# Attention and mixture-of-experts layer on eight cores: products at the quads' ends moved, causal masks of two quads added by VectorE, loads in longer runs

## The chip, the cores and the metric

The kernel runs on all 8 cores of one Trainium2 chip, one launch. Every core does the same program on its own tokens. The metric is the device time in microseconds of the slowest core.

## The reference

One transformer layer on x of shape (2, 1024, 128), float32:

```python
# attention: one shared key/value head of 64, 16 query heads of 64, a null key ahead of the keys
q  = (layernorm(x) @ Wq) as 16 heads, times 64 ** -0.5
kv = concat(null_kv, layernorm(x) @ Wkv)             # keys and values are the same
sim = einsum('bhid,bjd->bhij', q, kv), causal mask, softmax over j
out = einsum('bhij,bjd->bhid', attn, kv) @ Wout
x  = x + layernorm(out)
# feed-forward: gate of 8 experts, the best 2 weighted, each silu(t@w1)*(t@w3)@w2 with 352
# hidden units, and a shared expert with 192
x  = x + layernorm(moe(layernorm(x)) + shared(layernorm(x)))
```

## The kernel before, in words

**Split over cores.** Four cores share one batch entry; core c takes every fourth token as its 256 own tokens (queries, experts) and makes the keys of all 1024 tokens itself. There are no messages between cores.

**Precision.** Products in fp32r are made of a high and a low part: a value is rounded by ScalarE (`*_hi`), and VectorE or POOL subtracts to get `*_lo`; three products (hi*hi, lo*hi, hi*lo) or two stand for one.

**Start.** SP loads the keys' tokens in three parts (`keys_loaded[0..2]`: tiles 0-1, 2-3, 4-7), then `wide_f` (identity, key weights, gate), `wq`, masks, the first expert weights, own tokens, `wout`, and so on. VectorE makes statistics (L1267), normalises six of the eight tiles (L1288, `norm_done`), ScalarE two. TensorE meanwhile makes products of no use, `keep_warm` (L950), 24 of them, then transposes the eight tiles (L960), makes keys (L965, rounded by ScalarE in L631) and the first quad's queries (L779).

**Quads and steps.** The 16 heads are taken as 4 quads of 4 heads. A quad has steps; a step is one or two key tiles kb against the tokens that may see them (`ORDER` for quads 1 and 2, five steps of at most 1024 columns; `BLOCKED` for quads 0 and 3, six steps). For each step:
- TensorE makes the scores in PSUM, `score(s)`: for each tile a high part (L837, `k_hi` by `q_split`) and a low part (L841, `k_lo` by `q_hi`, whose rows also bring in the subtracted maxima), then for each tile the causal mask by a product of the identity with `maskt` (L865, 128 columns, bf16), then in some steps the edge keys (L869 to L871).
- ScalarE makes the exponential (L662 into `psums` for tile 0, L669 into `probs` for the others). There are two score buffers, so score(s) waits for the exponential of s-2.
- TensorE makes `weigh(s)` (L893, and L900 for edges): values by probabilities into `o_ps`. The first of a quad waits until ScalarE has copied the last quad's heads away (L601).
- POOL adds the probabilities up in `psums` (L419).

In the first score of a quad (`pos == 0`) all high parts come first, then the wait for `q_moved` (a copy of the queries by DMA) and for `rows_ready`, then the low parts.

**Beside it, the next quad.** The row maxima of quad q+1 are made while quad q runs: 14 units (`maximum_unit`, L794; VectorE reduces each, masked ones in L1188 and others in L1192), then the whole maxima (L1199, `m_ready`), their turn by TensorE (`turn_maxima`, L802), and VectorE's spreading of them into rows of `q_hi` (L1213, two halves, `rows_ready`). Also `queries(q+2)` (L779; ScalarE rounds, L579; VectorE takes the low part, L1177) and `denominators(q-1)` (L808, of the sums; VectorE transposes, inverts, transposes and scales: `normalize`, L1221 to L1237). All these use the three banks of `misc` in the order of `uses`; `take(use)` waits until the bank's use three before is read.

`FILL` (quads 1 and 2) and `FIRST_FILL` (quad 0) say which of these stand at which position of a quad. TensorE's order is written out: behind score(s+1) come the first two of the position's fills, the weigh steps of `WEIGH_AT[pos]` and the other fills. At the last step of a quad the fills come first, then the next quad's first score, then the weigh steps. VectorE's order is the fills' order, but for `den`, which goes to the end of the quad, with everything that normalises (in quad 0 `low_queries` goes there instead). VectorE also makes two sums at the start of quad 1 (L1314, L1316).

**After the quads.** The projection, the layer norms, the gate, 24 pieces of hidden units (L1098 up, L545 POOL's scaling by the gate, down) and the end.

## Time and profile before

| what | value |
|---|---|
| median of 3 runs | 127.59 us (127.52 to 129.07) |
| the profiled execution | 128.82 us, its slowest core's span 127.0 us |
| spans of the cores 0 to 7 | 123.1, 127.0, 125.1, 126.2, 125.2, 123.3, 123.0, 126.4 us |
| busy in the span of core 1 | PE 117.0 (92%), VectorE 91.0, POOL 79.9, ScalarE 77.6, weight loads 83.9 us |
| chain that ended last | PE 60%, POOL 11%, DVE 9%, issue 7%, DMA 5% |

The span runs from the first to the last instruction of the slowest core. PE is TensorE, PEld its weight loads, DVE VectorE, ACT ScalarE, SP the engine that issues the loads. In a timeline a row has the start and the length of one group of like instructions in us, engine, line, operation, what it writes and reads, the count, and in brackets the idle time before it and what ended that. In busy time by windows a row has the stretch, its length, and the busy us of PE, PEld, DVE, ACT and POOL with the number of instructions, then the granted clock of TensorE as a share of 2.4 GHz, the DMA engines' mean busy share and GB/s. In groups by form a row has the count, the busy us and mean ns of one, and the idle time before. Rows are of core 1, the slowest, where no other core is named.

### The profile page before, as it was taken

Reading aid. Unit: us, or ns where it says so; the run is one execution under the profiler, and the core shown is the slowest. Engines: PE = TensorE matmul, PEld = TensorE weight load, DVE = VectorE, ACT = ScalarE, POOL = GpSimd, SP = SyncE. Lnnn points to the kernel's source line nnn. Section 1 sums busy time; section 2 is a strip of 40 time slices with the busy share of each in tenths; the row PEclk is TensorE's granted clock in tenths of the full one; section 3 lists DMA queues with packets and bytes.
Section 4 is the critical chain, followed back from the end, with each engine's and each line's share of the span. In section 5 each row is a group of like instructions: output and inputs, shape, how many; then the busy total and the mean of one; then the engine's idle time right before and its main releaser. Section 6 shows DMA issues by size and latency. Waiting matters only on the chain.

```text
span 127.0 us, 2343 instructions; the slowest of 8 cores (123.0 to 127.0 us)
## 1 busy us (share of the span) xinstructions
PE 117.0 (92%) x788; PEld 83.9 (66%) x788; DVE 91.0 (72%) x251; ACT 77.6 (61%) x166; POOL 79.9 (63%) x82
## 2 busy tenths in 40 slices
PE   6995999899999999999999999999989999999960
PEld 2333656767775675546754665879489999988950
DVE  5528588576869868793838994786548488999923
ACT  4017894757559647236685426164859899965681
POOL 6003691097998899990999629149090699957800
PEclk9999997799999999999999999999999999999998
DMA  3899999728404070210000000000000000000001
GB/s 77 174 219 276 251 212 320 212 48 209 104 0 121 8 203 1 45 40 0 5 0 0 0 0 0 8 0 0 0 5 0 0 0 0 5 3 0 0 0 41
DMA packets 6703, 8.21 MB, mean 65 GB/s; under 512 B 412, under 2 KB 5596, under 8 KB 6692
## 3 DMA queue, kind: packets, MB, share of 16 engines
q1 hardware_dynamic: 6692, 8.07, 25.6%
q8 instruction: 6, 0.10, 0.3%
q14 instruction: 5, 0.04, 0.1%
HBM read 7.15 MB, written 0.13 MB: 57 GB/s over the span
## 4 chain that ended last, share of the span: by engine, by line
PE 60%; POOL 11%; DVE 9%; issue 7%; DMA 5%; ACT 4%; POOLq 1%; SPq 1%; DVEq 0%
PE o_ps L893 11%; POOL probs L545 11%; PE misc L794 9%; PE scores L841 8%; PE scores L837 7%; DMA xk_sb<-x_keys 5%; PE scores L1098 4%; PE misc L893 3%; PE misc L808 2%; DVE q_hi L1213 2%; PE misc L779 2%; PE scores L865 2%; PE misc L941 2%; DVE misc L1188 2%; PE scores L950 1%
## 5 line engine op out<-in xcount | busy, mean ns | idle before, releaser
L419 POOL TENSOR_TENSOR psums<-psums,probs 128x512 f32<-128x512 f32 (+6 forms) x27 | 29.9, 1108 | 9.8 <-ACT probs L669 3.5
L669 ACT ACTIVATE probs<-scores 128x512 f32<-128x512 f32 (+3 forms) x20 | 15.3, 768 | 14.7 <-PE scores L865 7.8
L545 POOL TENSOR_TENSOR probs<-probs,comb_wide 128x256 f32<-128x256 f32 x22 | 18.5, 873 | 6.6 <-ACT comb_wide L740 4.5
L1188 DVE CUSTOM_DVE_ANT_0 misc<-misc,wideb_sb 128x258 f32<-128x258 f32 (+2 forms) x32 | 14.6, 470 | 9.3 <-PE misc L794 9.2
L480 POOL TENSOR_TENSOR wu_lo<-wu_raw,wu_hi 128x752 fp32r<-128x752 f32 x8 | 14.3, 1787 | 4.4 <-ACT wu_hi L584 4.4
L837 PE MATMUL scores<-q_split,keys_both 128*128 128x512 f32 (+3 forms) x48 | 16.5, 376 | 0.0
L841 PE MATMUL scores<-q_hi,keys_both 128*128 128x512 f32 (+3 forms) x48 | 15.7, 368 | 0.7 <-DVE q_hi L1213 0.6
L1404 DVE TENSOR_TENSOR q_split<-probs,q_hi 128x256 fp32r<-128x256 f32 (+1 forms) x24 | 14.9, 643 | 1.2 <-ACT q_hi L728 1.2
L1192 DVE TENSOR_REDUCE m_part<-misc 128x1 f32<-128x384 f32 (+2 forms) x24 | 12.9, 552 | 1.0 <-PE misc L794 0.9
L794 PE MATMUL misc<-keys_both,q_split 128*128 128x258 f32 (+5 forms) x42 | 11.6, 362 | 0.6 <-DVE m_part L1188 0.6
L893 PE MATMUL o_ps<-probs,v_sb 128*64 128x256 f32 (+6 forms) x108 | 12.0, 352 | 0.0
L662 ACT ACTIVATE psums<-scores 128x512 f32<-128x512 f32 (+1 forms) x6 | 4.4, 740 | 11.6 <-PE scores L865 7.4
L728 ACT ACTIVATE q_hi<-probs 128x256 fp32r<-128x256 f32 (+1 forms) x24 | 9.6, 418 | 3.0 <-POOL probs L545 2.9
L841 PEld LDWEIGHTS scores<-q_hi,keys_both 128*128 128x128 f32 x48 | 9.4, 200 | 3.1 <-issue 1.6
L837 PEld LDWEIGHTS scores<-q_split,keys_both 128*128 128x128 f32 x48 | 9.1, 197 | 2.0 <-issue 0.8
L1098 PE MATMUL scores<-xo_hi,wu_hi 128*128 128x256 f32 (+1 forms) x46 | 9.6, 290 | 0.8 <-DVE probs L1398 0.4
L1398 DVE TENSOR_TENSOR probs<-xk_sb,scores 128x256 f32<-128x256 f32 (+1 forms) x23 | 9.2, 410 | 1.4 <-ACT xk_sb L717 1.4
L950 PE MATMUL misc<-key_scale 128*128 128x512 bf16 x27 | 9.1, 508 | 1.0 <-POOL eps_sb L469 1.0
L893 PEld LDWEIGHTS o_ps<-probs,v_sb 128*64 128x64 f32 x108 | 6.5, 136 | 4.7 <-issue 2.9
L794 PEld LDWEIGHTS misc<-keys_both,q_split 128*128 128x128 f32 x42 | 6.6, 189 | 4.3 <-issue 2.4
L717 ACT ACTIVATE xk_sb<-scores 128x256 f32<-128x256 f32 (+1 forms) x23 | 8.6, 381 | 1.1 <-DVE probs L1398 0.8
L1098 PE MATMUL scores<-xo_hi,wu_lo 128*128 128x256 f32 (+1 forms) x46 | 9.1, 279 | 0.0
(195 smaller groups left out, 261.8 us busy)
## 6 DMA issues: line engine op xcount, KB each, us to landing
wu_raw<-w_up SPq DMA_DIRECT2D x8, 376.0 KB, 6.7
q_hi<-q_split SPq DMA_DIRECT2D x3, 256.0 KB, 4.7
wout_sb<-wout SPq DMA_DIRECT2D x1, 512.0 KB, 10.5
heads_out<-select SPq DMA_DIRECT2D x1, 504.0 KB
psums<-wq SPq DMA_DIRECT2D x1, 384.0 KB, 7.6
xk_sb<-x_keys SPq DMA_DIRECT2D x2, 128.0 KB, 3.0
xk_sb<-x_keys SPq DMA_DIRECT2D x1, 256.0 KB, 6.8
wideb_sb<-wide_b SPq DMA_DIRECT2D x1, 168.5 KB, 6.5
```

The source lines that it names most:

```text
L419: eng.tensor_tensor(acc, acc, probs[:, step_no[s] % NPB, off:off + w], ALU.add).then_inc(summed, 1)
L480: pool.tensor_tensor(wu_lo[:, :, chunk(c)], wu_raw[:, c % NRAW, :, :], wu_hi[:, :, chunk(c)].bitcast(F32), ALU.subtract).then_inc(up_low, 1)
L545: pool.tensor_tensor(hidden[0:rows, i % NH, :], hidden[0:rows, i % NH, :], comb_wide[0:rows, gate, :], ALU.mult).then_inc(scaled, 1)
L669: done = act.activation(probs[:, step_no[s] % NPB, 0:total(parts) - first], step_cols(s)[:, first:total(parts)], ACT.Exp)
L794: mm = pe.matmul(bank[:, 0:n], queries_now[:, g * P:(g + 1) * P], k_hi[:, c0:c0 + n], start=True, stop=True)
L837: pe.matmul(dst, k_hi[:, kb * P:(kb + 1) * P], q_split[:, q % QB, cols], start=first, stop=False, skip_group_check=True)
L841: return pe.matmul(dst, k_lo[:, kb * P:(kb + 1) * P], q_hi[:, par, cols], start=False, stop=True, skip_group_check=True)
L893: mm = pe.matmul(bank[odd * DH:(odd + 1) * DH, dst], v_sb[:, kb, :], parity_of(src, odd), start=kb == 0 and (t0 == 0 or q == QUADS - 1), s ...
L1098: mm = pe.matmul(up_bank(i)[0:rows, m, :], weights[:, m, c0:c0 + rows], tokens[:], start=m == 0 and weights is wu_hi and tokens is xo_hi, ...
L1188: dve.tensor_tensor_reduce(out=bank, in0=bank, in1=maskn[:, 3 * P + 2 - n:], scale=1.0, scalar=LOWEST, op0=ALU.add, op1=ALU.max, accum_out ...
L1192: dve.tensor_reduce(part, bank, AX_X, ALU.max).then_inc(unit_max, 1)
L1404: dve.tensor_tensor(hidden_lo[0:rows, i % NHS, :], hidden[0:rows, i % NH, :], hidden_hi[0:rows, i % NHS, :].bitcast(F32), ALU.subtract).th ...
```

## The change

The change has these parts:
- **Products at the quads' ends.** The first score of the next quad takes a function `meanwhile` and calls it between its high and its low parts; in it stand the last position's fills and weigh steps. The turn of the maxima goes from position 3 to position 4, the last.
- **Masks.** For quads 1 and 2 the mask products are left out (`masked_by_dve`), and VectorE adds `maskt` to the 128 columns in PSUM (`causal`, one addition for each tile, 8 in a quad); ScalarE waits for it ahead of the exponential.
- **Denominators** of the last quad go from position 3 to position 0, and VectorE's transposition of them there (`turn_quad`), while the rest of the normalisation stays at the quad's end.
- **Warm-up.** 16 products, then 0, 4 and 8 behind each part of the keys' tokens; three single ones behind maxima 4, 7 and 8 of quad 0; weigh(0) goes ahead of the last maximum of quad 0.
- **Loads.** The host lays the keys' tokens, own tokens, `wout` and `w2` out so that a partition's tiles are contiguous: the same bytes to the same places, in longer runs.
- POOL's low part of the key weights waits for all six normalisations of VectorE instead of three.

```diff
-    WARM = (24, 3, 3, 8)
-    FILL = {0: ["max"] * 4, 1: ["max"] * 4 + ["q"], 2: ["max"] * 5, 3: ["max", "den", "mt"], 4: []}
+    WARM = (16, 3, 3, 8)
+    WARM_LOADED, WARM_UNITS = (0, 4, 8), (4, 7, 8)
+    FILL = {0: ["max", "max", "den", "max", "max", "max"], 1: ["max"] * 3 + ["q"], 2: ["max"] * 5, 3: ["max"], 4: ["mt"]}
+    def masked_by_dve(s):
+        return sum(t0 == GQ * kb for kb, t0, _ in steps[s][1]) if 0 < steps[s][0] < QUADS - 1 else 0
...
-                sp.dma_start(xk_sb[:, t0:t1, :], x_keys[t0 * P:t1 * P, :].rearrange("(t p) d -> p t d", p=P)
+                sp.dma_start(xk_sb[:, t0:t1, :], x_keys[:, t0 * D:t1 * D].rearrange("p (t d) -> p t d", d=D)
...
-                    sp.dma_start(x_sb[:], x_own.rearrange("(t p) d -> p t d", p=P)).then_inc(own_loaded, 16)
-                    sp.dma_start(wout_sb[:], wout.rearrange("(p k) n -> k p n", k=P)).then_inc(wout_loaded, 16)
+                    sp.dma_start(x_sb[:], x_own.rearrange("p (t d) -> p t d", d=D)).then_inc(own_loaded, 16)
+                    sp.dma_start(wout_sb[:], wout.rearrange("k (p n) -> k p n", n=D)).then_inc(wout_loaded, 16)
...
-            pool.wait_ge(norm_done, len(tiles_of("dve")) // 2)
+            pool.wait_ge(norm_done, len(tiles_of("dve")))
             low(1, wkv_lo[:], wkv_raw, wkv_hi[:])
-            pool.wait_ge(norm_done, len(tiles_of("dve")))
...
                 act.wait_ge(scores_ready, s + 1)
+                if masked_by_dve(s):
+                    act.wait_ge(causal_added, sum(map(masked_by_dve, range(s + 1))))
...
-            def score(s):
+            def score(s, meanwhile=None):
...
                     for part in made:
                         high(*part)
+                    if meanwhile:
+                        meanwhile()
                     if q == 0:
                         pe.wait_ge(kv_low, 1 if pos == 0 else 2)
                     else:
...
-                    if masked:
+                    if masked and not masked_by_dve(s):
...
             keep_warm(WARM[0], misc[:, MB - 1, :])
+            for loaded, n in zip(keys_loaded, WARM_LOADED):
+                pe.wait_ge(loaded, 16)
+                keep_warm(n, misc[:, MB - 1, :])
...
             for i in range(U):
+                if i == U - 1:
+                    weigh(0)
                 maximum_unit(0, i)
...
+                if i in WARM_UNITS:
+                    keep_warm(1, scores[:, 0, 1, :])
...
-            weigh(0)
             weigh(1)
...
-                if last:
-                    make(q, pos, slice(None))
-                if s + 1 < S and s + 1 >= BLOCK_STEPS:
-                    score(s + 1)
-                if not last:
+                def weigh_steps():
+                    for n in WEIGH_AT[pos] if 0 < q < QUADS - 1 else (pos,):
+                        if BLOCK_STEPS <= start[q] + n < S - 1:
+                            weigh(start[q] + n)
+
+                def end_of_quad():
+                    make(q, pos, slice(None))
+                    weigh_steps()
+
+                if last and s + 1 < S:
+                    score(s + 1, end_of_quad)
+                elif not last:
+                    if s + 1 >= BLOCK_STEPS:
+                        score(s + 1)
                     make(q, pos, slice(0, 2))
-                for n in WEIGH_AT[pos] if 0 < q < QUADS - 1 else (pos,):
-                    if BLOCK_STEPS <= start[q] + n < S - 1:
-                        weigh(start[q] + n)
-                if not last:
+                    weigh_steps()
                     make(q, pos, slice(2, None))
...
+            def causal(s):
+                if masked_by_dve(s):
+                    dve.wait_ge(scores_ready, s + 1)
+                at = 0
+                for kb, t0, t1 in steps[s][1] if masked_by_dve(s) else ():
+                    scored = step_cols(s)[:, at:at + P]
+                    dve.tensor_tensor(scored, scored, maskt, ALU.add).then_inc(causal_added, 1)
+                    at += QH * (t1 - t0)
...
+                behind = []
+                for pos, made in sorted(fill_of(q).items()):
+                    last = pos == start[q + 1] - start[q] - 1
+                    if not last:
+                        causal(start[q] + pos + 1)
+                    for kind, of, i in made:
+                        if kind == "q" and q == 0:
+                            behind.append(of)
+                        elif kind == "q":
+                            low_queries(of)
+                        elif kind == "max":
+                            maxima(of, i)
+                            if i == U - 1:
+                                whole_maxima(of)
+                        elif kind == "mt":
+                            for half in range(2):
+                                spread_rows(of, half)
+                        elif kind == "den":
+                            turn_quad(of)
+                    if last:
+                        causal(start[q + 1])
+                for of in behind:
+                    low_queries(of)
+                if q:
+                    normalize_quad(q - 1)
```

## Rows read from the trace of the kernel before

**Rows 1.** The spans of the cores and their mean granted clock.
```profile
core 1: 127.0 us, clock 0.984
...
core 5: 123.3 us, clock 0.998
```

**Rows 2.** The chain that ended last, core 1 (start us, us, what).
```profile
1.74 6.81 DMA xk_sb<-x_keys
```

**Rows 3.** Timeline, core 5, start (start us, us, engine line op out<-in xcount).
```profile
0.97 8.22 PE L950 MATMUL misc<-key_scale 128*128 128x512 bf16 x24 [0.97 <-POOL eps_sb L469]
...
5.54 0.84 DVE L1267 BATCH_NORM_STATS2 stats<-xk_sb 128x6 f32<-128x128 f32 x4
...
6.87 1.82 PEld L950 LDWEIGHTS misc<-key_scale 128*128 128x128 bf16 x9 [0.22 <-issue]
...
9.03 1.04 PE L960 MATMUL scores<-wide_sb,xn 128*128 128x128 f32 x8
...
11.97 0.60 ACT L631 ACTIVATE keys_both<-scores 128x512 fp32r<-128x512 f32 x1 [0.31 <-PE scores L965]
```

**Rows 4.** Timeline, core 1, start.
```profile
14.14 0.60 ACT L631 ACTIVATE keys_both<-scores 128x512 fp32r<-128x512 f32 x1 [0.32 <-PE scores L965]
```

**Rows 5.** Clock of core 1 at 20 to 24 us; timelines of cores 1 and 5.
```profile
20.00:24.00 4.00, 3.74 (x15) 3.32 (x16) 2.41 (x7) 1.45 (x6) 0.21 (x1) 0.57 1.02 298
...
26.37 0.69 DVE L1213 TENSOR_TENSOR q_hi<-misc,wide_sb 8x512 fp32r<-8x512 f32 x1 [0.48 <-PE misc L802]
...
22.64 0.69 DVE L1213 TENSOR_TENSOR q_hi<-misc,wide_sb 8x512 fp32r<-8x512 f32 x1 [0.48 <-PE misc L802]
```

**Rows 6.** Busy time by windows, core 1, quads 1 and 2.
```profile
39.43:53.22 13.79, 13.45 (x89) 8.75 (x88) 11.10 (x30) 8.28 (x12) 12.69 (x12) 1.00 0.25 70
55.08:68.77 13.69, 13.35 (x87) 8.32 (x86) 8.98 (x27) 9.10 (x12) 9.77 (x9) 1.00 0.00 1
```

**Rows 7.** Timeline, core 1, TensorE, a pair of mask products.
```profile
44.74 0.28 PE L865 MATMUL scores<-wideb_sb 128*128 128x128 bf16 x2
44.84 0.66 PE L794 MATMUL misc<-keys_both,q_split 128*128 128x258 f32 x3
```

**Rows 8.** Groups by form: VectorE on 128x128 from PSUM.
```profile
L1170 DVE TENSOR_TENSOR xo_lo<-scores,xo_hi 128x128 fp32r<-128x128 f32 x2 | 0.6, 292 | 0.1
...
L1344 DVE SCALAR_TENSOR_TENSOR x_rest<-misc,rstd,x_rest 128x128 f32<-128x128 f32 x1 | 0.4, 352 | 0.0
```

**Rows 9.** Timeline, core 1, TensorE, the end of quad 1.
```profile
52.35 1.08 PE L808 MATMUL misc<-psums,key_scale 128*64 128x512 f32 x4
...
53.36 0.39 PE L802 MATMUL misc<-wide_sb,m_all 128*8 128x128 f32 x2
...
53.68 0.73 PE L837 MATMUL scores<-q_split,keys_both 128*128 128x512 f32 x2
...
54.62 1.01 PE L841 MATMUL scores<-q_hi,keys_both 128*128 128x512 f32 x2 [0.21 <-DVE q_hi L1213]
...
55.64 1.52 PE L893 MATMUL o_ps<-probs,v_sb 128*64 128x320 f32 x12
...
57.30 0.50 PE L837 MATMUL scores<-q_split,keys_both 128*128 128x512 f32 x1
```

**Rows 10.** Timeline, core 1, VectorE, quad 1.
```profile
47.84 1.41 DVE L1177 TENSOR_TENSOR q_split<-misc,q_split 64x512 fp32r<-64x512 f32 x2 [0.88 <-ACT q_split L579]
...
53.79 1.29 DVE L1213 TENSOR_TENSOR q_hi<-misc,wide_sb 8x512 fp32r<-8x512 f32 x2 [0.57 <-PE misc L802]
...
55.11 0.72 DVE L1221 STREAM_TRANSPOSE den_t<-misc 128x512 f32<-128x512 f32 x1
```

**Rows 11.** Timeline, core 1, start of quad 2, ScalarE and TensorE.
```profile
55.74 1.02 ACT L662 ACTIVATE psums<-scores 128x1024 f32<-128x1024 f32 x1 [2.93 <-PE scores L865]
...
57.42 0.60 ACT L601 ACTIVATE o_sb<-o_ps 128x512 f32<-128x512 f32 x1 [0.65 <-PE o_ps L900]
...
58.90 1.08 PE L893 MATMUL o_ps<-psums,v_sb 128*64 128x512 f32 x4
```

More of the change, by code:

```diff
@@ L62, in sandwich_layer @@
 def sandwich_layer(nc, x_own, x_keys, wq, wide_f, wide_b, wout, w_up, sw2, w2, select, out):
-    TOK, D = x_own.shape
-    N = x_keys.shape[0]
+    TOK, D = out.shape
+    N = x_keys.shape[1] // D * P
     DH = 64
@@ L82, in sandwich_layer @@
     SHID = sw2.shape[0]
-    HID = w2.shape[0] // E
+    HID = w2.shape[1] // D * P // E
     K_SCALE = float(DH) ** -0.5
@@ L303, in sandwich_layer @@
         wout_centered, squared = sem("wout_centered"), sem("squared")
+        causal_added = sem("causal_added")
         x1_ready, x1_done = sem("x1_ready"), sem("x1_done")
@@ L448, in _ @@
                         sp.dma_start(down_w[0:rows, i, :], sw2[c0:c0 + rows, :]).then_inc(down_loaded, 16)
-                    sp.dma_start(down_w[:, min(gated):max(gated) + 1, :], w2.rearrange("(i p) d -> p i d", p=P)
+                    sp.dma_start(down_w[:, min(gated):max(gated) + 1, :], w2.rearrange("p (i d) -> p i d", d=D)
                                  ).then_inc(down_loaded, 16)
@@ L1215, in spread_rows, with turn_denominators, normalize @@
                                   ).then_inc(rows_ready, 1)
-            def normalize(n, bank, cols, pairs, tokens, source, copied):
-                small = slice(cols.start // 32, cols.stop // 32)
+            def turn_denominators(n, bank, cols):
                 dve.wait_ge(den_filled, n + 1)
                 dve.transpose(den_t[:, cols], bank[:, cols]).then_inc(den_turned, 1)
+            def normalize(n, cols, pairs, tokens, source, copied):
+                small = slice(cols.start // 32, cols.stop // 32)
                 dve.wait_ge(den_turned, n + 1)
@@ L1238, in normalize, with turn_quad @@
                                   ALU.mult).then_inc(o_done, 1)
+            def turn_quad(q):
+                turn_denominators(q, misc[:, use_no["den", q, 0] % MB, :], slice(0, HALF))
             def normalize_quad(q):
-                normalize(q, misc[:, use_no["den", q, 0] % MB, :], slice(0, HALF), slice(2 * q, 2 * q + 2),
-                          slice(0, TOK), o_sb[:, q % 2, :], True)
+                normalize(q, slice(0, HALF), slice(2 * q, 2 * q + 2), slice(0, TOK), o_sb[:, q % 2, :], True)
             def normalize_block(t):
                 half = slice(t * HALF // 2, (t + 1) * HALF // 2)
-                normalize(QUADS - 1 + t, DEN_LAST, half, slice(PAIRS - 2, PAIRS), slice(t * P, (t + 1) * P),
+                turn_denominators(QUADS - 1 + t, DEN_LAST, half)
+                normalize(QUADS - 1 + t, half, slice(PAIRS - 2, PAIRS), slice(t * P, (t + 1) * P),
                           O_BANKS[t][:, half], False)
@@ L1317, in _ @@
                     dve.wait_ge(x_summed, 1)
-                work = [use for pos, made in sorted(fill_of(q).items()) for use in made]
-                for use in [use for use in work if use[0] == ("den" if q else "q")]:
-                    work.remove(use)
-                    work.append(use)
-                for kind, of, i in work:
-                    if kind == "q":
-                        low_queries(of)
-                    elif kind == "max":
-                        maxima(of, i)
-                        if i == U - 1:
-                            whole_maxima(of)
-                    elif kind == "mt":
-                        for half in range(2):
-                            spread_rows(of, half)
-                    elif kind == "den":
-                        normalize_quad(of)
+                behind = []
[23 more added lines that the diff above has]
+                    normalize_quad(q - 1)
             def reciprocals(n, done, end):
@@ L1356, in _ @@
             link(dve.tensor_scalar(take_mean[:], ident, -1.0 / D, None, ALU.add))
+            turn_quad(QUADS - 2)
             normalize_quad(QUADS - 2)
@@ L1449, with rows_together @@
             select[half + owner, g, np.arange(P)] = 1
+    def rows_together(a):
+        return np.ascontiguousarray(a.reshape(-1, P, a.shape[1]).transpose(1, 0, 2).reshape(P, -1))
     same = {
         "wq": np.asarray(L0_attn_Wq),
-        "wide_f": None, "wide_b": None, "wout": np.asarray(L0_attn_Wout),
+        "wide_f": None, "wide_b": None, "wout": rows_together(np.asarray(L0_attn_Wout)),
         "w_up": np.ascontiguousarray(np.stack([side_by_side(L0_ffn_sw1, L0_ffn_w1),
                                                side_by_side(L0_ffn_sw3, L0_ffn_w3)], axis=1)),
-        "sw2": np.asarray(L0_ffn_sw2), "w2": np.asarray(L0_ffn_w2).reshape(E * HID, D), "select": select,
+        "sw2": np.asarray(L0_ffn_sw2), "w2": rows_together(np.asarray(L0_ffn_w2).reshape(E * HID, D)), "select": select,
     }
@@ L1486 @@
         in_maps.append({
-            "x_own": np.ascontiguousarray(x[b, c::per]), "x_keys": x[b, order], **same,
+            "x_own": rows_together(x[b, c::per]), "x_keys": rows_together(x[b, order]), **same,
             "wide_b": wide(spans_b, [(0, np.eye(P)), (0, mask_t), (0, mask_n), (0, mask_e)], bf16),
```

## The prediction

> **What bounds the kernel now.** I read first the spans of the cores: the slowest is core 1 with 127.0 us, core 5 needs 123.3 [rows 1]. The metric is the slowest core, so I ask what core 1 lacks. The chain of waits begins with the third load of the keys' tokens, 6.81 us on core 1, landed at 8.55 [rows 2]. The timelines of the two cores show the difference: on core 5 the statistics of that part start at 5.54, the eight transposes at 9.03 and the first rounding of keys at 11.97; on core 1 that rounding starts at 14.14 [rows 3, 4], 2.17 us later. The rest comes by 24 us: core 1 has a granted clock of 0.57 between 20 and 24 us, while core 5 has 0.998 as its mean over the whole span [rows 1], and the spreading of quad 0's last maxima starts at 26.37 against 22.64 [rows 5]. From there on the cores run alike: 3.73 us apart here, 3.7 at the end.
>
> On core 5 TensorE, and not the data, held the transposes back: its 24 warm-up products ended as the transposes began, while the last statistics had begun 3.5 us before [rows 3]. So the early part has two limits: the third load on the late cores, the warm-up on the early ones.
>
> In the middle quads TensorE is the bound: busy 13.45 of 13.79 us in quad 1's stretch between the maxima rows and the next maxima, VectorE 11.10, and 8.98 in quad 2's [rows 6]. What little TensorE waits is at the quads' ends: there the low halves of the first scores stand behind the maxima's way through VectorE.
>
> **Part 1, the start.** (a) The key, own-token, wout and w2 loads bring the same bytes in runs of 1 to 11 KB per partition instead of 512 bytes. No row prices that. Bounds: nothing (core 1 stays at 8.55), or all cores like core 5, whose statistics start at 5.54. The queue of SP keeps its order and its number of loads. I take the upper half, landing by about 7 us everywhere, since core 5 shows what a load not held up does and the third load goes from 512 runs to 128.
> The Trainium skill, "DMA: Bandwidth & Descriptors", gives in its opening table 512 B as the least size for line rate. By that rule 512-byte runs lose nothing and the third load stays where it is; this is rival B.
> (b) Warm-up products go from 24 to 28, the last 8 behind the third load. Late ones follow each other at 0.21 us (nine weight loads in 1.82; all 24 last 8.22) [rows 3]. 4 more are +0.85: transposes start at 9.9 instead of 9.03 on a core like core 5, all eight of them at once. So core 5's 123.3 becomes 124.15, if the load comes by 8.2 (8 products from there end at 9.9).
> (c) The low part of the key weights now waits on all six normalisations. These end on core 5 as the transposes begin, 2.9 us ahead of the rounded keys [rows 3], and POOL's step is a small one: nothing. If the load stays late, it is +0.15 on core 1, as normalising then ends just ahead of the transposes [rows 4].
> (d) weigh(0) goes ahead of the last maximum and fills a wait there; it is about 0.5 us of products and pushes the last maximum and the turn by some 0.3: -0.2. Three single warm-up products of 0.21 stand between the maxima, where TensorE waits on VectorE: between 0 and +0.6, I take 0 and keep the rest for the range.
> A core like core 5 then has 123.3 + 0.85 - 0.2 = 123.95, and I take it that late cores join it: without the late load core 1 lacks what started its later course, and with it the fall of the clock.
>
> **Part 2, the masks.** TensorE loses 16 mask products (8 tiles in each of two quads). A pair takes 0.10 us start to start, a single one at a quad's start 0.16 [rows 7]: in all -0.9. VectorE gains 16 additions of 128x128 in PSUM with a bf16 mask. No such row; nearest are a 128x128 subtraction from PSUM, 0.292, and one with three inputs, 0.352 [rows 8]. I take 0.28 each, 0.25 where two follow each other: 2.0 us in each quad; ends 0.2 and 0.4. Each sits between a step's scores and ScalarE's exponential, so that starts 0.3 to 0.6 later per step; its result is needed two steps on, and that is hidden except at the quad's start. In VectorE's queue the addition stands ahead of the maxima that TensorE makes after these scores, so any wait for scores delays these too.
>
> **Part 3, quad ends.** Before: denominators (52.35), turn of maxima (53.36), high halves (53.68), low halves from 54.62, mask, weigh(3) and weigh(4) from 55.64, and the next score at 57.30 [rows 9]: 3.95 us from the turn on, of which about 0.9 is waiting: highs and lows are two products each of 0.23 to 0.24 us at 512 columns, 0.94 in all, the mask 0.16, and from 53.68 to 55.64 they had 1.96. After: highs, turn, weigh(3), weigh(4), lows. The turn takes 0.33, the products 1.66, which cover VectorE's spreading of rows (1.29) [rows 10], the lows 0.47: 2.45 us, so 1.5 less per end. But the denominators no longer stand ahead of the turn. The turn needs m_ready: last maximum and one reduction, 53.22 before (the spreading at 53.79 less its wait of 0.57, [rows 10]); VectorE's way to it was covered by the 1.01 of denominators and is now covered by 0.47 of highs, and VectorE has the mask of the last tile ahead of it. So about 0.6 of the wait comes back.
>
> **Part 4, quad 1 on VectorE.** Between its spreading and m_ready it was busy 11.10 of 13.79 us [rows 6]. Added: masks 2.0, transposed denominators 0.72 (in the queue at position 0 and no longer behind the rows at 55.11 [rows 10]) = 13.8. Waits that stay: 0.88 for ScalarE's rounding of queries [rows 10], about 0.4 for the first scores, since the first mask stands ahead of the low queries and TensorE finishes the lows some 0.4 after the rows, and some 0.3 between steps: 15.4 against 13.8, so VectorE becomes the bound of this quad. It gets its start 0.47 later, as the highs go ahead of the turn in quad 0 (its turn had no wait). The turn at quad 1's end comes 1.6 + 0.47 = 2.1 later, minus the 1.5 saved behind it: +0.6 at quad 2's start. What is late there: the low queries and the two sums that VectorE makes at quad 1's start keep step 1's masks back, so that its exponential starts some 2 us later, which TensorE's products of position 0 absorb.
>
> **Part 5, quad 2.** VectorE has slack (8.98 + 2.7 of 13.7), TensorE's stalls decide. The first exponential started at 55.74, the lows' end; the copy of the heads ended at 58.02 and weigh(0) began at 58.90 [rows 11]. Now the exponential starts 0.5 after the lows (mask, hand-over), takes 1.02, the copy 0.60: TensorE has done score(1) and two maxima in 1.5 by then and waits 0.6. VectorE meanwhile makes the rest of quad 0's normalisation, about 1.7, and comes back to step 1's masks as weigh(0) starts; that exponential is needed only at position 2. Then max4 waits for the transposed denominators (0.4 to 0.65), and the turn for m_ready (0.6); the highs' 0.43 now stand ahead of the turn. Against that: masks -0.35, a maximum's wait of 0.3 that goes. Turn +1.7, behind it -1.3: +0.4.
>
> **The sum.** 123.95 + 0.6 + 0.4 = 124.95 us of span; the profiled execution took 128.82 with a span of 127.0, so 1.82 lie around it: 126.8. Against the profiled execution that is 2.0 less. The median of the runs, 127.59, lies 1.2 below the profiled one; my sum starts from the early cores, which don't share that luck, so I set it against 127.59 as it is: -0.6%. TensorE remains the bound from quad 3 on, and the tail keeps its length.
>
> **Rivals.**
> A, the middle hides: an addition takes 0.2 and VectorE's slack (4.7 us in quad 2, 2.7 in quad 1) takes it all. Then the middle gives: masks -0.9, and 0.4 for each of three ends: -2.1 in place of +1.0, hence 123.7. For: three ends with 0.9 of waiting each. Against: quad 1's count above. Chance 0.22, own range 123.4 to 125.0.
> B, the third load stays late: core 1 starts as before, +0.15; the bridged gap and single warm-up products still spare it the fall of the clock, worth 26.37 - 22.64 - 2.17 = 1.56 [rows 3 to 5]: 127.0 + 0.15 - 1.5 - 0.2 + 1.0 = 126.45 of span, 128.3. For: all bytes are the same, and eight cores load at once. Against: core 5. Chance 0.19. If the fall stays too, 129.8.
> C, slower: TensorE's new stalls (some 2 us in quad 1) bring its clock to the lower level, 1.2 GHz, as on core 1 between 20 and 24 us, after short products with waits between. A mean of 0.57 over 4 us is 3.4 us at half clock [rows 5], which cost up to 1.7. Three such falls on one core, two in quad 1 and one in quad 2: 126.8 + 5.1 = 131.9; it decides from two falls on (130.2). For: one slow core is enough. Against: quads 1 and 2 show 1.00 with their present waits [rows 6], and score and weigh products fill most of it. Chance 0.09.
> The change does what it says, since the mask condition is met in quads 1 and 2 only; that it covers 16 products of 788 and so does next to nothing is within the forecast.
>
> **Chances and range.** Forecast 0.50 (124.8 to 128.2), A 0.22, B 0.19, C 0.09. The range, 124.0 to 129.1, leaves out nearly half of A, and C. Two per cent is 2.6 us, about what a measurement can tell: faster is below 125.04: A, with 0.05 of the forecast's edge, 0.27; slower above 130.14: C, 0.09; within, 0.64.
>
> **What would show it.** Start: the last statistics at 5.5 to 7.5 on all cores, transposes in one row of eight near 9.9, no clock below 1.00 between 16 and 28. Masks: VectorE rows of 0.2 to 0.4, sixteen of them. Quad 1: VectorE above 13.5 us busy between spreading and m_ready, TensorE waiting at max1 and max4. Ends: lows straight behind weigh(4), a wait of about 0.6 ahead of the turn. Wrong: if the spans still spread by 3 to 4 us over the cores, the start's step fails; if quads 1 and 2 take less time than before, parts 4 and 5 do.

## The result: 0.7% slower, where 0.6% faster was forecast

| | kernel before | changed kernel |
|---|---|---|
| median of 20 runs each | 128.03 us (127.11 to 129.29) | 128.79 us (128.24 to 129.24) |
| the profiled execution, its slowest core's span | 128.82 us, 127.0 us | 128.45 us, 126.6 us |
| spans of the cores | 123.0 to 127.0 us | 125.8 to 126.6 us |

The ratio is 1.0071, 95% interval [1.0053, 1.0088]; it leaves out the executions in the chip's second, slower state, which some of the kernel before's were in, and so is not the quotient of the two medians. The number, 126.8 us, was 2.0 too low. The time lay inside the range and within 2%, but the sign was wrong. The change does two opposite things, and the spans show both: the late cores are gone, and the early ones have become about 3 us slower.

**The start came out as hoped.** The first fence is the timeline of core 1, changed kernel, at the start: VectorE's statistics, TensorE's transposes, ScalarE's first rounding of keys. The second is its busy time by windows (columns as before: PE, PEld, DVE, ACT, POOL, granted clock, DMA share, GB/s).

```profile
7.24 0.88 DVE L1303 BATCH_NORM_STATS2 stats<-xk_sb 128x6 f32<-128x128 f32 x4 [2.20 <-DMA xk_sb<-x_keys]
...
9.18 0.62 PE L972 MATMUL scores<-wide_sb,xn 128*128 128x128 f32 x4
...
10.02 0.84 PE L972 MATMUL scores<-wide_sb,xn 128*128 128x128 f32 x4 [0.21 <-DVE xn L1324]
...
12.56 0.60 ACT L636 ACTIVATE keys_both<-scores 128x512 fp32r<-128x512 f32 x1 [0.33 <-PE scores L977]
```
```profile
20.00:24.00 4.00, 3.69 (x32) 2.67 (x30) 2.55 (x8) 3.13 (x6) 1.48 (x1) 1.00 0.69 273
```

The third load now lands at 7.2 here instead of 8.55 [rows 2]. This is the latest core, and keys are rounded at 12.56 instead of 14.14 [rows 4]. The clock at 20 to 24 us is 1.00 instead of 0.57 [rows 5].

**Then the time is given back.** I compare core 5, which was early in both kernels, between events that both have. Columns: us before, us after, difference.

| stretch on core 5 | before | after | |
|---|---|---|---|
| start of the span to the first rounding of keys | 11.97 | 12.27 | +0.30 |
| first to second spreading of maxima, quad 0 | 5.38 | 6.26 | +0.88 |
| to quad 1's spreading | 11.74 | 12.39 | +0.65 |
| to quad 2's | 15.65 | 16.88 | +1.23 |
| to quad 3's | 15.56 | 15.45 | -0.11 |
| from there to the turn of the tokens behind the projection | 20.73 | 20.81 | +0.08 |

With the rest of the tail (+0.08) this is the 3.1 us between 123.3 and 126.4. The turn of the maxima itself has moved within a quad's end, so the single stretches don't say what a quad costs; the next score's start does, and by it core 1 loses 0.45 in quad 1 (30.93 to 31.38 after the second spreading), 0.26 in quad 2 (15.35 to 15.61) and 1.13 from there to the end.

**The loss in quad 3** is one that no step of mine had. Timeline of core 1, changed kernel, VectorE and POOL at the start of quad 3, and at the end of it:

```profile
70.71 1.80 POOL L486 TENSOR_TENSOR wu_lo<-wu_raw,wu_hi 128x752 fp32r<-128x752 f32 x1
...
71.20 1.86 DVE L1270 TENSOR_TENSOR heads_out<-o_sb,inv 128x512 f32<-128x512 f32 x1
...
76.80 1.78 POOL L486 TENSOR_TENSOR wu_lo<-wu_raw,wu_hi 128x752 fp32r<-128x752 f32 x1
...
77.30 1.82 DVE L1270 TENSOR_TENSOR heads_out<-o_sb,inv 128x512 f32<-128x512 f32 x1
...
79.27 1.58 PE L950 MATMUL misc<-wout_sb,heads_out 128*128 128x128 f32 x12 [0.63 <-DVE heads_out L1270]
```

VectorE's scaling of the heads takes 1.86 and 1.82 us; the kernel before has 0.69 and 0.78 for the same instructions, as POOL is not in a subtraction of `wu_lo` then. POOL's instruction keeps its 1.80. VectorE's ends 0.55 after POOL's, so that all but 0.14 of its 0.69 us lie behind POOL's end: it does not run at half rate, it all but stands still until POOL is through. The projection waits 0.63 for it. The Trainium skill, "SBUF — State Buffer", section "SBUF: two separate sides", says that VectorE and GpSimd share a pair of ports as "an exclusive lock, not a bandwidth split", which a VectorE operation with two inputs in SBUF takes against a GpSimd operation that reads SBUF; whichever starts first has it for the whole instruction. These rows agree: POOL's subtraction began first, both times, and kept its 1.80 and 1.78.

### The profile page after: what moved, and what is told of

Same layout as the page of the kernel before. It is cut to its first block, busy times and chain, and to the rows that moved or that the text cites. A ratio compares the mean times of both kernels' runs of the same rounds, so it can differ in the third digit from the quotient of the medians.

```text
span 126.6 us, 2350 instructions; the slowest of 8 cores (125.8 to 126.6 us)
## 1 busy us (share of the span) xinstructions
PE 114.2 (90%) x779; PEld 82.5 (65%) x779; DVE 95.9 (76%) x267; ACT 77.2 (61%) x166; POOL 79.6 (63%) x82
## 4 chain that ended last, share of the span: by engine, by line
PE 41%; DVE 25%; POOL 12%; issue 9%; ACT 5%; DMA 4%; POOLq 1%; SPq 1%; DVEq 0%
POOL probs L550 11%; PE o_ps L902 7%; PE misc L801 7%; DMA xk_sb<-x_keys 4%; PE scores L848 4%; PE scores L1119 4%; PE scores L844 3%; DVE heads_out L1270 3%; DVE q_split L1198 3%; DVE misc L1209 2%; DVE m_part L1213 2%; PE scores L959 2%; PE misc L902 2%; PE misc L950 2%; DVE inv L1259 2%
## 5 line engine op out<-in xcount | busy, mean ns | idle before, releaser
L844 PE MATMUL scores<-q_split,keys_both 128*128 128x512 f32 (+3 forms) x48 | 15.5, 353 | 0.0
L848 PE MATMUL scores<-q_hi,keys_both 128*128 128x512 f32 (+3 forms) x48 | 15.0, 354 | 0.1
L848 PEld LDWEIGHTS scores<-q_hi,keys_both 128*128 128x128 f32 x48 | 8.7, 188 | 1.5 <-DVE q_hi L1244 0.4
```

The source lines that it names most:

```text
L844: pe.matmul(dst, k_hi[:, kb * P:(kb + 1) * P], q_split[:, q % QB, cols], start=first, stop=False, skip_group_check=True)
L848: return pe.matmul(dst, k_lo[:, kb * P:(kb + 1) * P], q_hi[:, par, cols], start=False, stop=True, skip_group_check=True)
```

## The experiments

All were timed in five rounds beside the kernel before; ratios are to it. Runs in one heading stood on the same chip.

### Three parts of the change undone, and the start alone

**weigh0_back**: the changed kernel with weigh(0) behind the turn of the maxima again.

```diff
-                if i == U - 1:
-                    weigh(0)
                 maximum_unit(0, i)
...
             turn_maxima(0)
+            weigh(0)
             weigh(1)
```

> The changed kernel with weigh(0) of quad 0 behind the turn of the maxima again. The stretch from quad 0's first to its second spreading of maxima rows took 5.38 us before (core 5) and 6.27 in the changed kernel. Theory W (weigh(0) waits for the exponential and holds the last maximum back): 5.4 to 5.6 us, span about 0.3 to 0.5 less than the changed kernel (weigh(0)'s 0.5 us come back behind the turn), ratio 1.003. Rival S (the three single warm-up products do it): still 6.1 to 6.3, ratio 1.007.

Measured: 127.9 us, ratio 0.9967 [0.9945, 0.9989], below the 1.003 that I expected. The stretch of quad 0 is 5.38 again, the later ones are as in the changed kernel (12.40, 16.87, 15.46 on core 5), the spans 124.9 to 126.0. So the whole 0.88 is this one move, and nothing of it comes back behind the turn. Timeline of core 5, changed kernel:

```profile
21.20 0.65 PE L902 MATMUL o_ps<-psums,v_sb 128*64 128x256 f32 x4 [0.23 <-ACT probs L676]
...
21.68 0.61 PE L902 MATMUL o_ps<-probs,v_sb 128*64 128x192 f32 x8
...
22.22 0.38 PE L801 MATMUL misc<-keys_both,q_hi 128*128 128x258 f32 x1
...
22.64 0.43 DVE L1209 CUSTOM_DVE_ANT_0 misc<-misc,wideb_sb 128x258 f32<-128x258 f32 x1 [0.79 <-PE misc L801]
...
23.39 0.39 PE L809 MATMUL misc<-wide_sb,m_all 128*8 128x128 f32 x2
```

and of core 5 of this run:

```profile
21.63 0.42 DVE L1208 CUSTOM_DVE_ANT_0 misc<-misc,wideb_sb 128x258 f32<-128x258 f32 x1
...
22.37 0.39 PE L809 MATMUL misc<-wide_sb,m_all 128*8 128x128 f32 x2
```

weigh(0) is twelve products, 1.02 us from 21.20 to 22.22, and waits 0.23 for its exponential. It stands whole ahead of the last maximum, and VectorE then idles 0.79 for that maximum. Where it was before, it covered VectorE's way from the turn to the rows.

**port_wait**: the changed kernel, and POOL may begin its last two subtractions of `wu_lo` in this region only after the scaling of the heads.

```diff
             for c in range(LOW_FIRST + len(LOW_ON_POOL), NCHUNK - 1):
+                pool.wait_ge(o_done, QUADS - 2)
                 low_experts(c)
...
+            pool.wait_ge(o_done, QUADS - 1)
             low_experts(NCHUNK - 1)
```

> The changed kernel, but POOL's last two low parts of the expert weights (1.8 us each) wait until VectorE has scaled the heads of quads 1 and 2, so that neither scaling runs beside one of them. Theory P (VectorE's scaling with both inputs in SBUF stands still while POOL's subtraction runs; in the changed kernel both collide, 1.85 us each instead of 0.69): scalings of 0.7 to 0.8, the projection of quads 0 to 2 starts 0.6 to 0.9 us earlier, the span goes from 126.6 to about 125.9, ratio to before about 1.001. Rival N (what is late is the normalisation as a whole, since it stands behind the quad's last work): scalings stay near 1.8 or the projection starts no earlier, span 126.4 to 126.8, ratio 1.006 to 1.008.

Measured: 128.29 us, ratio 1.0005 [0.9982, 1.0029]. Timeline of core 1:

```profile
70.42 0.69 DVE L1272 TENSOR_TENSOR heads_out<-o_sb,inv 128x512 f32<-128x512 f32 x1
...
71.19 2.72 POOL L486 TENSOR_TENSOR wu_lo<-wu_raw,wu_hi 128x752 fp32r<-128x752 f32 x1 [1.22 <-DVE heads_out L1272]
...
76.97 0.69 DVE L1272 TENSOR_TENSOR heads_out<-o_sb,inv 128x512 f32<-128x512 f32 x1
```

The scalings take 0.69. From quad 3's spreading to the turn of the tokens it is 20.30 instead of 20.81 on core 1. So the collision costs 0.5 of the time, and not the 2.2 by which the two scalings grew: most of it is beside other work. The two engines still collide, only later: POOL's instruction takes 2.72, as VectorE is in a 1.22 us step on `wout_sb` when it begins, and VectorE's next step, `x_rest`, takes 2.03 in place of 0.41. So 0.5 is what this wait gives back, and not the price of every collision.

**no_singles**: the changed kernel without the three single warm-up products.

```diff
-    WARM_LOADED, WARM_UNITS = (0, 4, 8), (4, 7, 8)
+    WARM_LOADED, WARM_UNITS = (0, 4, 8), ()
```

> The changed kernel without the three single warm-up products behind maxima 4, 7 and 8. Theory W: the stretch between the two spreadings stays at 6.1 to 6.3 us, and no core's clock falls, ratio 1.006 to 1.008. Rival S: it falls to 5.6 or less, ratio 1.003. A third way: the clock of some core falls between 16 and 24 us (mean below 1.00 there) and that core becomes the slowest, 127.5 and more of span.

Measured: 128.89 us, ratio 1.0062 [1.0039, 1.0084], no other than the changed kernel's 1.0071. Quad 0's stretch stays 6.26 to 6.28 on seven cores: the singles cost nothing. On core 7 it is 7.53. Windows of core 7:

```profile
16.00:20.00 4.00, 3.70 (x13) 2.54 (x14) 3.04 (x8) 1.85 (x5) 0.94 (x2) 0.74 1.06 361
20.00:24.00 4.00, 3.94 (x30) 3.14 (x30) 2.31 (x7) 2.86 (x6) 1.34 (x1) 0.84 0.55 219
```

Its granted clock fell to the lower level for part of this stretch, and that took 1.27 us. Core 7 had rounded its keys first of all (11.57), so that it ends at 126.9 beside a slowest core of 127.0, and the time hardly shows it.

**start_only**: the kernel before with the loads in longer runs and 16, 0, 4, 8 warm-up products, but no singles and nothing else.

```diff
-    WARM = (24, 3, 3, 8)
+    WARM = (16, 3, 3, 8)
+    WARM_LOADED = (0, 4, 8)
```

(and the `rearrange` lines of the loads, and the products behind `keys_loaded`, as in the change.)

> The kernel before with the loads in longer runs and the warm-up of 16, then 0, 4 and 8 products behind the keys' parts; nothing else. Theory L (the loads in longer runs take away the late third part, and with it the fall of the clock): last statistics start at 5.5 to 8.0 on all cores, first rounding of keys at 11.6 to 12.6, spans 123.0 to 124.0 on all cores, ratio 0.975 to 0.985. Rival: without the single warm-up products the clock still falls on some core, slowest span 125 to 126, ratio 0.99 to 1.00.

Measured: 126.58 us, ratio 0.9878 [0.9846, 0.9911]. Keys are rounded between 11.69 and 12.73 on all cores, spans 123.2 to 124.9. Cores 1 and 4 fell in clock (0.73 and 0.85 on core 4 in the two windows from 16 us), and their stretch took 6.94 against 5.38 on the others. That is 1.56, the size that the prediction read off [rows 3 to 5]. The ratio lies between the two that I expected, as the rival's fall of the clock came, on two cores. So the start is worth 1.2% and more, and the change throws it away later.

### Masks and quad ends, two by two

All four have the new loads, the new warm-up with the singles, and weigh(0) at its old place. **old_pe** is start_only with the three singles: the old ends, the masks on TensorE. **old_dve** has the old ends and the masks of quads 1 and 2 on VectorE. **new_pe** is the changed kernel with weigh(0) back, POOL's two waits and the masks on TensorE. **new_dve** is the same with the masks on VectorE. What is called the new ends here is thus more than the order of products: the denominators' new place and POOL's waits are in it, and no run takes them apart. The line that turns the masks off, new_pe against new_dve:

```diff
     def masked_by_dve(s):
-        return sum(t0 == GQ * kb for kb, t0, _ in steps[s][1]) if 0 < steps[s][0] < QUADS - 1 else 0
+        return 0
```

old_dve against old_pe adds the same function, the counter `causal_added`, ScalarE's wait for it, and the additions in VectorE's order, at the places where the change has them:

```diff
+                for pos, made in sorted(fill_of(q).items()):
+                    last = pos == start[q + 1] - start[q] - 1
+                    if not last:
+                        causal(start[q] + pos + 1)
...
+                    if last:
+                        causal(start[q + 1])
```

> Order of the quads' ends as before, masks on TensorE as before; loads in longer runs, new warm-up with the three single products. Theory L: as in the run of the start alone, but no core's clock falls: all cores 1.00 between 12 and 28 us, 5.38 us between quad 0's two spreadings, spans 123.0 to 124.1, ratio 0.975 to 0.985. Rival (the single products cost time or don't hold the clock): 6 us or more there, slowest span 124.5 to 125.

> As old_pe, but the masks of quads 1 and 2 are added by VectorE, at the same places as in the changed kernel. Theory V (the masks on VectorE are what costs in the middle): the stretches between the spreadings of maxima, 11.74, 15.65 and 15.56 us before, become 12.0 to 12.2, 16.5 to 17.0 and 15.3 to 15.8; span 1.0 to 1.5 above old_pe, ratio 0.988 to 0.992. Rival E (the reordered ends cost): the stretches stay within 0.2 of before or fall by TensorE's 0.4 a quad, span equal to old_pe or 0.8 less.

> The changed kernel with weigh(0) back behind the turn, POOL's last two low parts waiting for the scaled heads, and the masks of quads 1 and 2 on TensorE. Only the order at the quads' ends and the denominators' place differ from old_pe. Theory V: stretches between spreadings 12.0, 15.4 to 16.0, 15.2 to 15.6 (the turn a bit later, the products behind it back by 1.0), span 0.5 to 1.5 below old_pe, ratio 0.968 to 0.980. Rival E: 12.4, 16.5 to 16.9, 15.5, span equal to or above old_pe by up to 1.0.

> The changed kernel with weigh(0) back behind the turn and POOL's last two low parts waiting for the scaled heads; new ends, masks on VectorE. The two repairs were worth 0.9 and 0.5 us singly; if they add, spans are 124.3 to 125.4 and the ratio 0.990 to 0.995; new_dve less new_pe is then the price of VectorE's masks in the new order: 1.0 to 2.0 us by theory V, 0 to 0.3 by rival E.

| kernel | us | ratio, interval | spans | keys to turn of tokens, core 5 |
|---|---|---|---|---|
| old_pe | 126.05 | 0.9826 [0.977, 0.9882] | 122.8 to 123.9 | 74.37 |
| old_dve | 126.55 | 0.9866 [0.9808, 0.9925] | 123.3 to 124.6 | 74.85 |
| new_pe | 126.34 | 0.9842 [0.9782, 0.9902] | 123.5 to 124.5 | 74.83 |
| new_dve | 127.43 | 0.9922 [0.9893, 0.995] | 124.0 to 125.7 | 75.71 |

The last column, in us from the first rounding of keys to the turn of the tokens, tells apart what the intervals can't: the start is not in it. The eight cores of each of the four kernels agree in it within 0.13. The kernel before has 74.35 there, so that old_pe is the kernel before from the keys on, and the changed kernel 77.07. The masks on VectorE cost 0.48 with the old ends and 0.88 with the new ones; the new ends cost 0.46 and 0.86. Neither gains, and together they cost 0.4 more than apart. The costs are about half of what I had expected of the masks. Of new_pe theory V had expected 0.5 to 1.5 us less span than old_pe: that failed, and rival E, a cost of up to 1.0, holds for the ends beside the masks. And new_dve to the changed kernel is +1.36: the 0.88 of weigh(0) and the 0.5 of the collision, so nothing is missing in the account.

Why the ends don't gain, timelines of core 5, TensorE and ScalarE, end of quad 2 and start of quad 3. First old_pe:

```profile
65.36 0.39 PE L803 MATMUL misc<-wide_sb,m_all 128*8 128x128 f32 x2
65.67 0.74 PE L838 MATMUL scores<-q_split,keys_both 128*128 128x512 f32 x3
...
66.61 0.69 PE L842 MATMUL scores<-q_hi,keys_both 128*128 128x512 f32 x3 [0.20 <-DVE q_hi L1219]
...
67.42 1.52 PE L894 MATMUL o_ps<-probs,v_sb 128*64 128x320 f32 x12
...
67.53 0.60 ACT L663 ACTIVATE psums<-scores 128x512 f32<-128x512 f32 x1 [1.69 <-PE scores L866]
...
69.09 0.39 PE L838 MATMUL scores<-q_split,keys_both 128*128 128x256 f32 x1
...
70.64 0.60 PE L894 MATMUL o_ps<-psums,v_sb 128*64 128x256 f32 x4
...
76.10 1.60 PE L942 MATMUL misc<-wout_sb,heads_out 128*128 128x128 f32 x12
```

Then new_pe:

```profile
64.74 0.63 PE L846 MATMUL scores<-q_split,keys_both 128*128 128x512 f32 x3
...
65.75 0.38 PE L811 MATMUL misc<-wide_sb,m_all 128*8 128x128 f32 x2 [0.38 <-DVE m_all L1231]
...
66.06 1.51 PE L904 MATMUL o_ps<-probs,v_sb 128*64 128x320 f32 x12
...
67.73 0.73 PE L850 MATMUL scores<-q_hi,keys_both 128*128 128x512 f32 x3
...
68.45 0.36 PE L846 MATMUL scores<-q_split,keys_both 128*128 128x256 f32 x1
...
68.68 0.60 ACT L671 ACTIVATE psums<-scores 128x512 f32<-128x512 f32 x1 [2.35 <-PE scores L876]
...
69.65 0.60 ACT L608 ACTIVATE o_sb<-o_ps 128x512 f32<-128x512 f32 x1
...
70.40 0.65 PE L904 MATMUL o_ps<-psums,v_sb 128*64 128x256 f32 x4 [0.25 <-ACT o_sb L608]
...
75.91 1.60 PE L952 MATMUL misc<-wout_sb,heads_out 128*128 128x128 f32 x12
```

The order is as intended: the lows stand straight behind the weigh steps and wait for nothing. But the wait that went was 0.20, and the one ahead of the turn is 0.38. And the exponential starts 1.15 later (68.68 for 67.53), though this core had rounded its keys 0.50 earlier (11.65 for 12.15), since the lows that end the score are now behind the weigh steps. ScalarE does two exponentials ahead of the copy of the heads; the copy ends at 70.25, and weigh(0) of quad 3 waits for it. From the next score on to that weigh it is 1.95 us in new_pe and 1.55 in old_pe: 0.4 given back. Quad 2 starts in the same way: its first weigh waits 0.24 for the copy in new_pe, and in the changed kernel, where the mask comes ahead of the exponential too, 0.81:

```profile
57.75 1.08 PE L902 MATMUL o_ps<-psums,v_sb 128*64 128x512 f32 x4 [0.81 <-ACT o_sb L606]
```

(core 1, changed kernel). I take this for the interaction of 0.4, as both parts make the same exponential late; no run shows it by itself.

### The two parts of the start

**layout_only** is the kernel before with the longer runs alone; **warm_only** is the kernel before with the new warm-up (16, then 0, 4, 8, and the singles) and the loads as before.

```diff
-                sp.dma_start(xk_sb[:, t0:t1, :], x_keys[t0 * P:t1 * P, :].rearrange("(t p) d -> p t d", p=P)
+                sp.dma_start(xk_sb[:, t0:t1, :], x_keys[:, t0 * D:t1 * D].rearrange("p (t d) -> p t d", d=D)
```

(layout_only, with own tokens, `wout` and `w2` alike.)

> The kernel before with one part of the change alone: the keys' tokens, own tokens, wout and w2 laid out in longer runs; 24 warm-up products ahead of everything as before, no single ones. Theory L (the longer runs alone bring the third load early on every core): the first rounding of keys starts within 11.7 to 12.7 us on all cores, the spans lie within 2 us of each other save where the clock falls between 16 and 24 us (two cores of eight did that without the single products), and the slowest core has 124 to 125.5: ratio 0.985 to 0.993. Rival W (the warm-up products behind the loads did it, or the load was late on one chip by chance): one or two cores round their keys at 13.5 to 14.5 and the slowest span is 126 or more: ratio 0.997 to 1.003.

> The kernel before with the new warm-up alone (16 products, then 0, 4 and 8 behind the three loads of the keys, three single ones behind maxima 4, 7 and 8) and the loads as before, in runs of 512 bytes. Theory L: the third load still lands late on some cores, whose first rounding of keys starts at 14 us or later; with the bridging products their clock stays at 1.00 between 16 and 24 us, so that the slowest core lies some 2.0 above the others: span 125 to 126.5, ratio 0.985 to 0.995. Rival W (the warm-up does it): all cores round keys by 12.7, the slowest span is 123.9 or less, ratio 0.98 to 0.985.

Measured: layout_only 126.92 us, ratio 0.9852 [0.9815, 0.9889], spans 122.5 to 124.7; warm_only 127.21 us, ratio 0.9867 [0.9831, 0.9903], spans 123.3 to 125.5. The times are alike, the reasons are not. With the longer runs all eight cores round keys between 11.23 and 12.02. With the warm-up alone four cores are still late, at 13.80 to 14.15, and none falls in clock at 16 to 24 us. Core 0 of each, first layout_only (last statistics, then second spreading), then warm_only (last statistics, then keys):

```profile
6.35 0.84 DVE L1267 BATCH_NORM_STATS2 stats<-xk_sb 128x6 f32<-128x128 f32 x4
...
24.14 0.69 DVE L1213 TENSOR_TENSOR q_hi<-misc,wide_sb 8x512 fp32r<-8x512 f32 x1 [0.48 <-PE misc L802]
```
```profile
8.58 0.87 DVE L1273 BATCH_NORM_STATS2 stats<-xk_sb 128x6 f32<-128x128 f32 x4 [2.58 <-DMA xk_sb<-x_keys]
...
14.15 0.60 ACT L632 ACTIVATE keys_both<-scores 128x512 fp32r<-128x512 f32 x1 [0.32 <-PE scores L969]
```

Core 0 of layout_only has its data early and loses 1.56 to the clock (its stretch is 6.94 against 5.37 to 5.39); it alone makes 124.7 out of 123.5. The longer runs take away the lateness, the warm-up products the fall, and each alone leaves the slowest core with the other. Why old_pe is best is seen in this: it has both.

The kernel before loses the clock in one more place, which I had not looked at: on cores 2, 3 and 4 the granted clock is 0.66, 0.69 and 0.73 at 12 to 16 us, after TensorE's 24 products had ended near 8 us and it had waited 0.71, 2.12 and 1.03 for `xn`. With cores 1 and 7 that makes five cores of eight that fell once. None of the other eleven kernels has a core below 1.00 at 8 to 16 us, layout_only and warm_only included.

## Why the prediction was wrong

**(a) The load: right.** All cores became early, and the longer runs did it (layout_only). Rival B, with a third load that stays late, did not come; the rule of the Trainium skill's "DMA: Bandwidth & Descriptors", section "Specifications", on which it leant would have left 512-byte runs as they were, and the measurement decides for the longer ones. The time that B gave, 128.3, is nearer to the result than mine, but for another reason; that is luck.

**(b) Warm-up: too dear.** +0.85 was forecast for a core like core 5, +0.30 was measured. The transposes stand behind all 28 products as they had stood behind the 24, and start at 9.32 in place of 9.03 on core 5. But the first products follow each other at 0.43 us and only the later ones at 0.21, and where that changes is not the same on every core: on core 5 at 6.87 before [rows 3], at 5.64 in the changed kernel. Timeline of core 5, changed kernel:

```profile
5.64 3.34 PEld L959 LDWEIGHTS misc<-key_scale 128*128 128x128 bf16 x16 [0.28 <-issue]
```

The 24 products took 6.80 to 8.24 us on the eight cores before, 8.22 on core 5, and the 28 take 7.58 to 8.69. The one core that I reckoned from was a slow one, so that 0.21 for a late product was right, and 0.85 for the start of the transposes was not.

**(c) POOL's wait: not nothing.** It costs core 5 nothing, but on four cores of eight, core 1 among them, the first product of the keys waits 0.20 for POOL's low part of the key weights. Timeline of core 1, changed kernel:

```profile
11.06 0.50 PE L977 MATMUL scores<-early,wkv_hi 128*128 128x512 f32 x1 [0.20 <-POOL wkv_lo L482]
```

No core of the six kernels with POOL's old wait (the kernel before, start_only, old_pe, old_dve, layout_only, warm_only) shows it. The prediction had 0.15 for it, but only with a late load.

**(d) weigh(0): the first step that failed outright.** Forecast -0.2, measured +0.88, an error of 1.1. I had it as "about 0.5 us of products" in a wait; it is twelve products of 1.02 us ahead of the last maximum, the start of VectorE's way to the turn, and it uncovers the stretch behind the turn. The singles at nothing were right.

**Clock: right.** No fall in the changed kernel; rival C did not come, though TensorE's waits in quads 1 and 2 did.

**Part 2, masks: prices right.** Sixteen additions, 293 ns as a mean and 4.1 us busy in all (core 1, groups by form), where I took 280 ns and 2.0 us for each of two quads:

```profile
L1222 DVE TENSOR_TENSOR scores<-scores,wideb_sb 128x128 f32<-128x128 f32 x16 | 4.1, 293 | 2.1 <-PE scores L848 2.1
```

**Part 3, ends: near.** Behind the turn 1.5 and 1.3 us were to go at the two ends; on core 1 it is 1.39 (3.94 to 2.55) and 1.03 (3.73 to 2.70). Most of that is no gain, as the high halves and a wait now stand ahead of the turn, which the prediction had said. Measured by new_pe against old_pe on core 5, from the last maximum of the quad to the next score and without the denominators' 1.01, the gain is 0.41 at quad 1's end (4.24 to 3.83) and 0.12 at quad 2's (4.05 to 3.93). I had 0.9 of waiting less the 0.6 that comes back, from the end of quad 1 alone [rows 9], where the second low product also waits within its group; at quad 2's end the row has a wait of 0.20 only.

**Parts 4 and 5, quads 1 and 2: near.** +0.6 and +0.4 were forecast for the next score's start, +0.45 and +0.26 were measured, and not by chance: the turns came 1.84 and 1.29 us later, where 2.1 and 1.7 were forecast, and the stretches behind them give the 1.39 and 1.03 back. VectorE is the engine that is late in quad 1: windows of core 1 from the spreading to `m_ready`, quads 1 and 2:

```profile
37.81:52.93 15.12, 13.07 (x71) 8.10 (x70) 13.15 (x38) 7.76 (x11) 11.50 (x11) 1.00 0.16 49
54.67:68.37 13.70, 11.98 (x72) 7.96 (x70) 10.55 (x36) 8.44 (x11) 9.66 (x9) 1.00 0.01 2
```

15.1 us, where I worked out 15.4, and 13.15 of them busy against 11.10 of 13.79 [rows 6]. The waits stand where I put them: at the first maximum (0.72), ahead of the turn (0.41, 0.63) and at weigh(0) of quad 2 (0.81 for my 0.6):

```profile
40.06 0.49 PE L801 MATMUL misc<-keys_both,q_split 128*128 128x130 f32 x2 [0.72 <-DVE q_split L1198]
...
52.96 0.39 PE L809 MATMUL misc<-wide_sb,m_all 128*8 128x128 f32 x2 [0.41 <-DVE m_all L1230]
```

**"The tail keeps its length": the second step that failed.** +1.13 from quad 3's start on, where I had nothing. Of this the collision is 0.5 (port_wait). The other 0.6 is in new_pe against old_pe too, from quad 3's next score to the turn of the tokens (17.43 to 18.03 on core 5): 0.4 of it is the late exponential, and the cause of the last 0.2 stays open. I had counted the start of quad 2 and not the same start of quad 3, and had not asked what POOL does while VectorE scales the heads. Timeline of core 1, kernel before, the same two instructions:

```profile
70.14 1.79 POOL L480 TENSOR_TENSOR wu_lo<-wu_raw,wu_hi 128x752 fp32r<-128x752 f32 x1
...
72.45 0.69 DVE L1237 TENSOR_TENSOR heads_out<-o_sb,inv 128x512 f32<-128x512 f32 x1
```

POOL was through at 71.93, half a microsecond ahead of the scaling, because the transposition of the denominators (0.72) stood between the rows and the scaling. The change takes just this transposition away from there.

**The sum.** Forecast for the early core: +0.85 - 0.2 + 0.6 + 0.4 = +1.65. Measured: +0.30 + 0.88 + 0.45 + 0.26 + 1.13 = +3.0 (two cores' readings), against 3.1 in the spans. The two failed steps come to 2.2 more than forecast; the warm-up and parts 4 and 5 came out 0.8 below it, so that the sum hides a third of the miss. The base was off too, by 0.44: the median of three runs, 127.59, is 128.03 in twenty. Rival A was out: the middle hides nothing.

## What to carry to other kernels

Where slack is filled with a moved step, price the whole step on the chain that it now precedes, and ask what it covered at its old place. When an instruction of VectorE with two inputs in SBUF moves, look up what POOL does at that time; an order that works may rest on a gap of half a microsecond. Reckon a start from all the cores, and not from one. Measure the parts of a bundle apart: here the start is worth 1.7%, and weigh(0)'s move, the masks and the new ends each cost time; old_pe, the start alone with the singles, beats both kernels at 126.05 us.

## What the hardware showed that I had not expected

- VectorE's scaling, 0.69 us by itself, takes 1.82 to 1.86 when POOL's 1.8 us subtraction has begun 0.5 us earlier, and POOL loses nothing. Where VectorE's 1.22 us step on `wout_sb` has begun 0.16 us before it (port_wait), POOL's takes 2.72 in place of 1.79.
- The same bytes in longer runs brought the third load of the keys early everywhere: in the ten profiled kernels with them the last statistics start between 4.95 and 7.44 us on all 80 cores. With runs of 512 bytes (the kernel before, warm_only) they start at 7.98 to 8.58 on 7 cores of 16.
- Three single products of 0.2 us between maxima go with an undisturbed clock: in the eight profiled kernels that have them no core of 64 falls below 1.00 at 16 to 24 us. In the four that lack them (the kernel before, start_only, no_singles, layout_only) 6 cores of 32 do, each for 1.3 to 1.6 us. start_only and old_pe differ in these three products alone: over their six executions each, 13 cores of 48 have a mean granted clock of 0.984 or less in start_only, and none of 48 is below 0.988 in old_pe.
